# A graph network kernel: tiles moved to one place modulo 512 bytes, and a warm-up that reads a constant

## The chip, the cores and the metric

The kernel runs on one core of a Trainium2 chip. The metric is the device time in microseconds. The median of three runs before the change is 86.47 us (86.47 to 86.63).

## What is computed

Two layers of a graph network on 256 nodes with 512 features and 4096 edges (src, dst, weight):

```
h = relu(layernorm(x))
x = x + normalise(adjacency + identity) @ (h @ W0) + bias0
h = relu(layernorm(x))
xn = layernorm(h) * gamma + beta
T0 = xn;  T1 = prop(T0);  Tk = 2 prop(Tk-1) - Tk-2     (k = 2, 3, 4)
g = sum over k of Tk @ cheb_W[k].T + cheb_b
x = x + xn @ lin_W.T + lin_b + leaky(g)
```

The adjacency of the first layer has a 1 wherever an edge exists; prop() of the second is a product with the weighted adjacency, scaled on both sides with the inverse root of the degree. Everything is float32.

## The kernel before, in words

**Precision by two parts.** Each float32 operand is split into a high part (rounded to the format that TensorE reads at full pace, F32R) and a low part, the remainder. A product is then three products: high by high, low by high, high by low. That is why there are t_hi and t_lo (the transposed activations, stationary), w_hi and w_lo (the weights, moving), sup_hi, sup_lo, b_hi, b_lo (the recurrence's terms, moving) and p_hi, p_lo (the propagation matrix, stationary).

**TensorE's order.** The program of TensorE (from L656) is written out by hand and fixes the order: 12 warm-up products that nobody reads (L672); the counts of edges from one-hot rows (L660, 256 columns, bf16), with the transposes of u between them (L678); x @ W0 (L708, L733) and its product with the adjacency (L763); the weighted adjacency from 32 chunks of edges (weighted(), L749, two products of 512 columns for each chunk), broken up by the transposes and by the first Chebyshev weights; the remaining weights (z_first, z_second, z_low: L708 and L797), the spread of the inverse roots (L837), and four propagations of 12 products (L827), with the next weights between them as cover; then the linear layer (L708 for the first half of the nodes, L815 for the second). The recurrence is evaluated backwards, so weight s = 1 is cheb_W[4].

**Slots.** W_SLOT = [0, 1, 0, 1, 2, 3, 0] says which of four weight buffers each product uses: slots 0 and 1 are tiles of their own, slots 2 and 3 lie over the one-hot tile, which is free by then. b_hi and b_lo have two buffers: sup_hi and sup_lo for the first and third propagation, b_hi1 and b_lo1 for the second and fourth.

**Places in SBUF.** sb() allocates tile after tile. The program's places, in bytes of a partition, are 35008 for t32, 39104 for t_hi, 43200 for t_lo, 63680 for w_hi0, 96448 for sup_hi, 104640 for adj: all 192 modulo 512, as their sizes are multiples of 512. Behind them lie iota, warm (256 bf16, 512 bytes, at 108224), eye, ones_r (110272, also 192 modulo 512), a number of small tiles, and pad_edges (32 bytes). Then comes the memory of the edges: onehot at 114432, wdst_r at 147200, src_r at 212736, and over it, once the edges are used up, w_hi2 and w_hi3, w_lo2 and w_lo3, p_hi, p_lo, diag_hi, diag_lo, b_hi1, b_lo1: all 256 modulo 512. So a product of t_hi and w_hi2 has its two operands 64 bytes apart in this sense, as has one of p_hi and sup_hi; one of t_hi and w_hi0, or of src_r and wdst_r, or of p_hi and b_hi1, hasn't.

**The warm-up.** VectorE's first instruction clears warm (L397), and TensorE waits for that (L670) before its first product. The tile serves as both operands. The language keeps a few constants in SBUF, among them a bf16 1.0 of one element in each partition, which GpSimd writes ahead of a barrier of all engines (L888).

Of the kernel before, what the change touches and what calls it, by code (L numbers as in the profile page):

```python
# [22 lines left out]
F32 = mybir.dt.float32  # L23
F32R = mybir.dt.float32r
BF16 = mybir.dt.bfloat16
# [4 lines left out]
P = 128  # L30
N = 256
# [29 lines left out]
def build(nc, x, edges, edge_w, w0, wt, cols, rows, out):  # L61
    ctx = ExitStack()
    with ctx:
        def sb(name, shape, dt, where=ctx):
            return where.enter_context(nc.sbuf_tensor(name, shape, dt))

        def sem(name):
            return ctx.enter_context(nc.semaphore(name))
# [16 lines left out]
        adj = sb("adj", [P, NH, N], F32R)  # L85
        iota_i = sb("iota_i", [P, N], I32)
        iota = sb("iota", [P, N], BF16)
        warm = sb("warm", [P, N], BF16)
        eye = sb("eye", [P, P + N], F32)
        ones_r = sb("ones_r", [P, P], F32R)  # L90
        half_neg = sb("half_neg", [P, NH], F32)
# [24 lines left out]
        dinv_m2 = sb("dinv_m2", [P, NH], F32)  # L116


        sb("pad_edges", [P, 8], F32)
        edge_mem = ExitStack()  # L120
        onehot = sb("onehot", [P, EC // QUAD, 2, QUAD, N], BF16, edge_mem)
        wdst_r = sb("wdst_r", [P, EC, 2, N], F32R, edge_mem)
# [26 lines left out]
        sup_ps, aw_ps = pair_c, pair_d  # L149
# [14 lines left out]
        iota_made, iota_cast, eye_clear, eye_made, onesr_made, half_made = (sem(n) for n in (  # L164
            "iota_made", "iota_cast", "eye_clear", "eye_made", "onesr_made", "half_made"))
        edges_cast, ew_hi_made, ew_ready = sem("edges_cast"), sem("ew_hi_made"), sem("ew_ready")
        warm_made = sem("warm_made")
        onehots = sem("onehots")

        wdst_hi, wdst_lo, wdst_lo_act = sem("wdst_hi"), sem("wdst_lo"), sem("wdst_lo_act")  # L170
# [29 lines left out]
        @block.sync  # L200
        def _(sp):
            sp.dma_start(ed_i[:], edges).then_inc(in_edges, 16)
            for h in range(NH):
                sp.dma_start(x_sb[:, h], x[h * P:(h + 1) * P, :]).then_inc(in_x[h], 16)
            sp.dma_start(ew[:], edge_w).then_inc(in_ew, 16)
            w0_rows = w0.rearrange("(c p) f -> p c f", p=P)
            sp.dma_start(raw[:, 0, 0:PC], w0_rows[:, 0:PC]).then_inc(in_w0_first, 16)
            sp.dma_start(raw[:, 0, PC:DC], w0_rows[:, PC:DC]).then_inc(in_w[0], 16)
            sp.wait_ge(in_w0_first, 16)
            sp.wait_ge(in_w[0], 16)  # L210
            sp.dma_start(row_bias[:, 0:1], rows[:, 0:1]).then_inc(in_bias0, 16)
            sp.dma_start(col_gb[:], cols).then_inc(in_cols, 16)
            for s in range(1, NW):
                if s >= RAW:
                    sp.wait_ge(wlo_made, PIECE * (s - RAW + 1))
                sp.dma_start(raw[:, s % RAW],
                             wt[s - 1].rearrange("(c p) f -> p c f", p=P)).then_inc(in_w[s % RAW], 16)
                if s == RAW:
                    sp.dma_start(row_bias[:, 1:3], rows[:, 1:3]).then_inc(in_bias1, 16)
            for n, (h, span) in enumerate(OUT_PARTS):  # L220
                sp.wait_ge(res_made, n + 1)
                sp.dma_start(out[h * P:(h + 1) * P, span], res[:, h, span]).then_inc(out_done, 16)
            sp.wait_ge(out_done, 16 * len(OUT_PARTS))
# [170 lines left out]

        @block.vector
        def _(dve):
            nc.vector.memset(warm[:], 0.0).then_inc(warm_made, 1)  # L397
            dve.wait_ge(iota_made, 1)
            nc.vector.tensor_copy(iota[:], iota_i[:]).then_inc(iota_cast, 1)
            dve.wait_ge(in_edges, 16)  # L400
# [256 lines left out]
        def _(pe):  # L657
# [9 lines left out]
                    mm = count_chunk(c, c == 0, c == EC - 1)  # L667
                return mm

            pe.wait_ge(warm_made, 1)  # L670
            for _ in range(WARM_MATMULS):
                nc.tensor.matmul(aw_ps[0][:, 0:N], warm[:, 0:P], warm[:], start=True, stop=True)  # L672


            def turn(h, ready, done):
# [46 lines left out]
            for h in range(NH):  # L722
                for q in range(NH):
                    mm = nc.tensor.matmul(deg_ps[:, 2 * h:2 * h + 2], adj[:, q, h * P:(h + 1) * P], ones_r[:, 0:2],  # L724
                                          start=q == 0, stop=q == NH - 1)
# [4 lines left out]
            for h in range(NH):  # L730
                for c in range(DC):
                    pe.wait_ge(wlo_made, c // PC + 1)
                    mm = nc.tensor.matmul(sup_ps[h][:], t_hi[:, c, h * P:(h + 1) * P], w_lo[0][:, c],  # L733
                                          start=False, stop=c == DC - 1)
# [24 lines left out]
            for q in range(NH):  # L759
                for part, made, tile in ((0, suphi_made, sup_hi), (1, suplo_made, sup_lo)):  # L760
                    pe.wait_ge(made, q + 1)
                    for h in range(NH):
                        mm = nc.tensor.matmul(agg_ps[h][:], adj[:, q, h * P:(h + 1) * P], tile[:, q],  # L763
                                              start=part == 0 and q == 0, stop=part == 1 and q == NH - 1)
# [129 lines left out]
```

## Time and profile before

| | |
|---|---|
| median of 3 runs | 86.47 us |
| the profiled execution | 86.51 us |
| its span, first to last instruction | 84.7 us |
| TensorE busy | 81.1 us (96%) |
| VectorE busy | 65.9 us (78%) |
| ScalarE busy | 48.1 us (57%) |
| GpSimd busy | 9.7 us (11%) |

Times in the rows are microseconds from the start of the span unless marked ns. PE is TensorE's matmul, PEld its load of the stationary operand (which overlaps the product before), DVE is VectorE, ACT ScalarE, POOL GpSimd, SP SyncE; L708 is line 708 of the kernel. Products are pipelined: a product's own duration is longer than the time from one start to the next.

### The profile page before, as it was taken

To read this page: it belongs to the slowest core of one execution; us is meant where nothing else is said; L and a number is where in the kernel's file an instruction comes from. 1 tells how busy PE (TensorE), PEld (TensorE's weight loads), DVE (VectorE), ACT (ScalarE), POOL (GpSimd) and SP (SyncE) were. 2 spreads that over 40 slices of the span, in tenths; PEclk is the share of its full clock that TensorE was granted. 3 is DMA by queue.
4 is the path that set the end of the run, shared out by engine and by line. 5 is a ranking of instruction groups with operands and counts; after the bars stand their busy time and mean duration, and the time that the engine had idled before them with its cause. 6 is when DMAs were issued, how large, how long until landed. Compare 5 with 4: busy or idle time off the path is not lost.

```text
span 84.7 us, 1182 instructions
## 1 busy us (share of the span) xinstructions
PE 81.1 (96%) x398; PEld 65.3 (77%) x398; DVE 65.9 (78%) x113; ACT 48.1 (57%) x92; POOL 9.7 (11%) x20
## 2 busy tenths in 40 slices
PE   5999999999999999999999999999999999999970
PEld 3679877784887788888888888888788888888960
DVE  3799998997995899999999057690587598796670
ACT  6194999778799799999900190740545220220400
POOL 6100333440026202000000030000000000000000
PEclk9999999999999999999999999999999999999999
DMA  0885189999999972999600860003910000000033
GB/s 15 255 263 228 19 165 334 397 402 398 393 389 421 426 261 87 225 376 313 249 5 7 250 239 0 0 0 77 374 44 8 0 0 0 0 0 0 0 124 124
DMA packets 6805, 14.54 MB, mean 172 GB/s; under 512 B 784, under 2 KB 1040, under 8 KB 6800
## 3 DMA queue, kind: packets, MB, share of 16 engines
q1 hardware_dynamic: 5152, 9.23, 34.9%
q0 software_dynamic: 1648, 5.24, 17.8%
q8 instruction: 3, 0.05, 0.2%
q14 instruction: 2, 0.02, 0.1%
HBM read 9.75 MB, written 0.52 MB: 121 GB/s over the span
## 4 chain that ended last, share of the span: by engine, by line
PE 96%; DVE 1%; issue 0%
PE bank L708 30%; PE bank L749 17%; PE bank L827 13%; PE bank L797 11%; PE bank L660 10%; PE bank L815 3%; PE bank L672 3%; PE bank L763 3%; PE bank L678 2%; PE bank L733 2%; PE bank L724 1%; DVE res L654 1%; PE bank L837 0%; DVE warm L397 0%
## 5 line engine op out<-in xcount | busy, mean ns | idle before, releaser
L440 DVE TENSOR_TENSOR w_lo<-raw,w_hi 128x1024 fp32r<-128x1024 f32 x14 | 16.4, 1218 | 0.0
L749 PE MATMUL bank<-wdst_r,src_r 128*128 128x512 f32 x64 | 15.4, 392 | 0.0
L303 ACT ACTIVATE wdst_r<-onehot,ew_hi 128x256 fp32r<-128x256 bf16 x32 | 13.9, 500 | 0.0
L749 PEld LDWEIGHTS bank<-wdst_r,src_r 128*128 128x128 f32 x64 | 11.9, 188 | 2.5
L708 PE MATMUL bank<-w_hi,t_hi 128*128 128x512 f32 x52 | 13.5, 397 | 0.0
L708 PE MATMUL bank<-w_hi,t_lo 128*128 128x512 f32 x52 | 13.2, 394 | 0.0
L708 PEld LDWEIGHTS bank<-w_hi,t_lo 128*128 128x128 f32 x52 | 9.7, 188 | 2.2
L708 PEld LDWEIGHTS bank<-w_hi,t_hi 128*128 128x128 f32 x52 | 9.5, 188 | 2.2 <-issue 0.3
L295 ACT ACTIVATE w_hi<-raw 128x1024 fp32r<-128x1024 f32 x10 | 10.0, 1052 | 1.2 <-DMA raw<-wt 1.2
L797 PE MATMUL bank<-w_lo,t_hi 128*128 128x512 f32 x40 | 10.0, 391 | 0.0
L411 DVE TENSOR_TENSOR onehot<-iota,ed 128x512 bf16<-128x512 bf16 (+1 forms) x14 | 9.8, 762 | 0.0
L660 PE MATMUL bank<-onehot 128*128 128x256 bf16 x64 | 9.0, 300 | 0.0
L797 PEld LDWEIGHTS bank<-w_lo,t_hi 128*128 128x128 f32 x40 | 7.4, 188 | 1.6
L660 PEld LDWEIGHTS bank<-onehot 128*128 128x128 bf16 x64 | 6.7, 107 | 1.8 <-issue 0.3
L427 DVE TENSOR_TENSOR wdst_r<-onehot,ew_lo 128x1024 fp32r<-128x1024 bf16 (+1 forms) x6 | 6.5, 1126 | 0.0
L243 POOL DMA_DIRECT2D src_r<-onehot x6 | 3.9, 654 | 18.2 <-PE bank L749 10.7
L303 ACT ACTIVATE wdst_r<-onehot,ew_lo 128x256 fp32r<-128x256 bf16 x10 | 4.7, 496 | 0.0
L388 ACT ACTIVATE b_hi<-b_mem 128x512 fp32r<-128x512 f32 x2 | 1.3, 633 | 5.2 <-DVE b_mem L548 5.2
L376 ACT ACTIVATE a_lo<-bank 128x256 f32<-128x256 f32 x2 | 0.7, 382 | 6.0 <-PE bank L749 6.0
L672 PE MATMUL bank<-warm 128*128 128x256 bf16 x12 | 2.7, 415 | 1.1 <-DVE warm L397 1.1
L393 ACT ACTIVATE leaky<-act_out 128x512 f32<-128x512 f32 x2 | 1.3, 632 | 4.2 <-DVE act_out L635 4.2
L366 ACT ACTIVATE b_mem<-bank 128x512 f32<-128x512 f32 x2 | 1.2, 600 | 4.3 <-PE bank L827 4.3
(114 smaller groups left out, 109.9 us busy)
## 6 DMA issues: line engine op xcount, KB each, us to landing
raw<-wt SPq DMA_DIRECT2D x6, 1024.0 KB, 6.2
src_r<-onehot POOLq DMA_DIRECT2D x2, 1024.0 KB, 10.1
src_r<-onehot POOLq DMA_DIRECT2D x4, 512.0 KB, 5.2
raw<-w SPq DMA_DIRECT2D x2, 512.0 KB, 5.8
w_hi<-wt POOLq DMA_DIRECT2D x1, 1024.0 KB, 10.4
x_sb<-x SPq DMA_DIRECT2D x2, 256.0 KB, 2.9
row_bias<-rows SPq DMA_DIRECT2D x1, 512.0 KB, 12.2
row_bias<-rows SPq DMA_DIRECT2D x1, 256.0 KB, 2.7
```

The lines of the kernel that those rows point to most:

```text
L243: pool.dma_start(src_r[:, at:at + count].rearrange("p (g c) n -> p g c n", c=QUAD), onehot[:, first // QUAD:(first + count) // QUAD, 0]).t ...
L295: nc.scalar.activation(w_hi[slot][:, part], raw[:, s % RAW, part], ACT.Copy).then_inc(whi_made, 1)
L303: nc.scalar.activation(wdst_r[:, c, part], onehot[:, c // QUAD, 1, c % QUAD], ACT.Copy, scale=scale[:, c:c + 1]).then_inc(made, 1)
L411: return nc.vector.tensor_tensor(rows_out.rearrange("p r (m t) -> p r m t", t=2), nodes, ends.unsqueeze(2).broadcast_to(pairs), ALU.is_equal)
L427: nc.vector.tensor_tensor(wdst_r[:, chunks, 1], onehot[:, first // QUAD, 1, at:at + count], ew_lo[:, chunks].unsqueeze(2).broadcast_to([P, ...
L440: nc.vector.tensor_tensor(w_lo[slot][:, part], raw[:, s % RAW, part], w_hi[slot][:, part].bitcast(F32), ALU.subtract).then_inc(wlo_made, 1)
L660: mm = nc.tensor.matmul(count_ps[q][:, 0:N], onehot[:, c // QUAD, 1, c % QUAD, q * P:(q + 1) * P], onehot[:, c // QUAD, 0, c % QUAD], star ...
L672: nc.tensor.matmul(aw_ps[0][:, 0:N], warm[:, 0:P], warm[:], start=True, stop=True)
L708: mm = nc.tensor.matmul(ps[h][:], (t_hi, t_lo)[a][:, c, h * P:(h + 1) * P], (w_hi, w_lo)[w][slot][:, c], start=first and n == 0 and j == 0 ...
L749: mm = nc.tensor.matmul(aw_ps[m][:], src_r[:, c % SRC_RING, m * P:(m + 1) * P], wdst_r[:, c].rearrange("p t n -> p (t n)"), start=c == 0, ...
L797: mm = nc.tensor.matmul(ps[h][:], t_hi[:, c, h * P:(h + 1) * P], w_lo[slot][:, c], start=False, stop=done is not None and c == DC - 1)
L827: mm = nc.tensor.matmul(z_ps[k][h][:], pt[:, m, h * P:(h + 1) * P], bt[:, m], start=False, stop=n == 2 and m == NH - 1)
```

## The change

The tile warm, its semaphore, VectorE's clearing and TensorE's wait are dropped. The warm-up products read the constant bf16 1.0, repeated over 128 and 256 columns by an access pattern. The pad ahead of the edges' memory grows from 8 to 120 float32, so that all from onehot on lies 512 - 448 = 64 bytes lower.

```diff
-        warm = sb("warm", [P, N], BF16)
...
-        sb("pad_edges", [P, 8], F32)
+        sb("pad_edges", [P, 120], F32)
...
-        warm_made = sem("warm_made")
...
-            nc.vector.memset(warm[:], 0.0).then_inc(warm_made, 1)
...
-            pe.wait_ge(warm_made, 1)
+            one_p, one_n = (nc.const_aps.tensor(1.0, (P, width), BF16) for width in (P, N))
             for _ in range(WARM_MATMULS):
-                nc.tensor.matmul(aw_ps[0][:, 0:N], warm[:, 0:P], warm[:], start=True, stop=True)
+                nc.tensor.matmul(aw_ps[0][:, 0:N], one_p, one_n, start=True, stop=True)
```

## Rows read from the trace of the kernel before

**Rows 1.** The page: granted clock in 40 slices, and the chain's shares by engine.
```profile
PEclk9999999999999999999999999999999999999999
...
PE 96%; DVE 1%; issue 0%
```

**Rows 2.** The chain that ended last, in order: start us, us, what.
```profile
0.83 0.18 DVE warm L397
...
1.05 2.74 PE bank L672 x12
3.79 2.56 PE bank L660 x12
...
8.74 2.69 PE bank L660 x24
...
35.81 3.63 PE bank L708 x16
39.43 1.81 PE bank L797 x8
41.25 7.29 PE bank L749 x32
...
52.50 1.85 PE bank L797 x8
54.35 3.73 PE bank L708 x16
58.08 2.80 PE bank L827 x12
60.88 1.85 PE bank L797 x8
62.73 1.83 PE bank L708 x8
64.56 2.73 PE bank L827 x12
67.29 1.83 PE bank L708 x8
...
70.96 2.79 PE bank L827 x12
73.76 2.75 PE bank L708 x12
76.51 2.76 PE bank L827 x12
```

**Rows 3.** The timeline of TensorE, from 40.9 to 43.4 and on to 48.2.
```profile
41.08 2.70 PE L749 MATMUL bank<-wdst_r,src_r 128*128 128x512 f32 x11
...
43.16 5.38 PE L749 MATMUL bank<-wdst_r,src_r 128*128 128x512 f32 x23
```

**Rows 4.** The timeline at the start and near 10.4 us; brackets: idle, releaser.
```profile
0.29 0.11 POOL L888 MEMSET const-bfloat16-1.0<- 128x1 bf16 x1
...
2.54 0.23 DVE L401 CAST ed<-ed_i 128x128 bf16<-128x128 int32 x1 [0.82 <-DMA ed_i<-edges]
...
10.37 0.22 PEld L660 LDWEIGHTS bank<-onehot 128*128 128x128 bf16 x3 [0.17 <-DVE onehot L411]
```

**Rows 5.** The timeline near 27.2, 31.8 and 34.0 us.
```profile
27.04 0.54 DVE L514 TENSOR_SCALAR u<-u,mv,rs 128x512 f32<-128x512 f32 x1
27.24 0.75 PEld L678 LDWEIGHTS bank<-eye,u 128*128 128x128 f32 x7 [0.25 <-issue]
...
31.05 0.68 DVE L534 TENSOR_TENSOR t_lo<-t,t_hi 128x512 fp32r<-128x512 f32 x1
...
31.79 0.38 PEld L708 LDWEIGHTS bank<-w_hi,t_lo 128*128 128x128 f32 x2
...
32.79 2.35 DVE L440 TENSOR_TENSOR w_lo<-raw,w_hi 128x1024 fp32r<-128x1024 f32 x2
```

**Rows 6.** The timeline of VectorE from 10 to 84 us: the last b_lo.
```profile
75.25 0.69 DVE L560 SCALAR_TENSOR_TENSOR b_lo<-b_mem,b_hi 128x512 fp32r<-128x512 f32 x1 [0.17 <-ACT b_hi L388]
```

## The prediction

> **What bounds the kernel now.** I read the page's chain of waits first: TensorE holds 96% of the span [rows 1], so what changes the end is the number of TensorE's products, the time from one to the next, or a wait in front of them. Then the same chain in order of time [rows 2], whose pieces follow each other without a hole. Each piece divided by its count is the pace of its products, since a piece ends where the next begins. All the 512-column products have the same shapes and the same kind of data, and still their paces differ:
>
> - 35.81 to 41.25: 24 products in 3.63 + 1.81 = 5.44 us, 226.7 ns each. Stationary t_hi or t_lo, moving w_hi0 or w_lo0: all at byte 192 modulo 512.
> - 54.35: 3.73 us for 16, 233.1 ns each. Stationary at 192, moving w_hi2 at 256.
> - 58.08 and 70.96: 2.80 and 2.79 us for 12, 233.3 and 232.5 ns each. Stationary p_hi or p_lo at 256, moving sup_hi or sup_lo at 192.
> - 62.73 and 67.29, and one more piece behind it with the same numbers: 1.83 us for 8, 228.8 ns each. Stationary 192, moving w_hi3 or w_lo3 at 256.
> - 41.25: 7.29 us for 32. Both operands at 256, entered from a 192/192 stretch. The timeline splits it: the first 11 span 2.70 us, so 10 steps take 2.70 - 0.39 (one product's own duration) = 2.31 us, 231 ns each; the last 23 span 5.38 us, 22 steps in 4.99 us, 226.8 ns each [rows 3]. So 256/256 is as good as 192/192 once it has settled, and what costs is the crossing: about 10 x 4.3 = 43 ns.
> - 73.76 and 76.51: 2.75 and 2.76 us for 12, 229.6 ns on average over the 24. Both have operands at one place (192/192, then 256/256), but each begins with a crossing.
>
> So the trace itself shows three prices: 226.7 ns settled at one place, about 233 or 229 ns with operands 64 bytes apart, and some 40 ns for each crossing.
>
> **The change, part by part.** *The places.* The dropped tile takes 512 bytes away, which leaves everything behind it where it was modulo 512; the wider pad adds 480 - 32 = 448. All from onehot on moves by -64, from 256 to 192, where t_hi, w_hi0, sup_hi and the others in front are already. No tile in front of iota moves at all. So from now on each 512-column product has both operands at 192 and each neighbour too: no 64-byte difference and no crossing is left.
>
> From 54.35 to 76.51 + 2.76 = 79.27 there are ten pieces (nine in [rows 2], and at 69.13 the like of 67.29) with 16 + 12 + 8 + 8 + 12 + 8 + 8 + 12 + 12 + 12 = 108 products, in 24.92 us. At 226.7 ns they take 24.48 us: 0.44 less. One thing stays: the two products with diag, just before 52.50, break the rhythm, and the 8 products behind them (52.50, 1.85 us, 231 ns each, all at 192) are still disturbed. The settling at 41.25 took ten products, so I leave two disturbed ones, 0.01 us, in the stretch. **Saved there: 0.43 us.**
>
> At 41.25 the crossing goes: **0.04 us.** It is carried on: the products with diag wait for VectorE's diagonal, and the chain that leads to it begins with the end of just these 32 products.
>
> What I count at nothing: before 34 us there are crossings as well, but waits stand behind them. The turn of u at 27.24 has its first load 0.25 us after the idle begins, and the second half of u is written by VectorE until about 27.58 (27.04 + 0.54), just as the fifth load wants it; the load for t_lo starts at 31.79, right behind the write of t_lo that ends at 31.05 + 0.68 = 31.73; the second half of w_lo for the first Chebyshev weight is the first of the two written from 32.79, so it ends near 34.0, and TensorE, which is at these products since about 33.8, needs it as the third, right after [rows 5]. These dates are VectorE's, which the places don't touch. Bounds: nothing, or 0.05 us for each of two crossings; I take nothing.
>
> *The warm-up.* The 12 products are 2.74 us at 1.05 and wait for VectorE's clearing of warm, ended at 0.83 + 0.18 = 1.01 [rows 2]. The constant is written at 0.29 + 0.11 = 0.40 [rows 4], so they can begin when VectorE does, at about 0.80, 0.25 us earlier. The next products need the first one-hot, and VectorE starts on that after the edges landed (its cast at 2.54, idle 0.82 us for that DMA) [rows 4]: dropping VectorE's clearing moves nothing of it. TensorE would be 0.25 us early until 10.37, where its load already idles 0.17 us for a one-hot [rows 4]; there the lead turns into a longer wait. **Worth: 0**; bounds 0.25 gained (D, below) and the loss of rival B. Semaphore and tile cost nothing else.
>
> *Late next.* When TensorE gets faster in the last stretch, its feeders' work starts earlier too, since it hangs on TensorE's own results; only the cover shrinks, by 12 or 16 products x 6 ns = 0.1 us at most. The tightest is b_lo in the fourth propagation: its second half is written until 75.25 + 0.69 = 75.94 [rows 6] and read by the sixth of that propagation's products, at 76.51 + 5 x 0.23 = 77.7. 1.7 us less 0.1 is ample.
>
> Sum: 0.43 + 0.04 = 0.47 us off the profiled execution's 86.51, whose span is 84.7 with 1.8 around it: 86.04. The median of the runs shown is 0.04 below that execution, so **86.0 us**. A difference of 0.2%, 0.17 us, is about what a measurement of this kernel can tell from no change.
>
> **The rivals.**
>
> *A. The place is not the cause.* The stationary load of the next product and the moving reads of this one don't meet, and the paces differ by something else, such as what the other engines write meanwhile; then the change moves nothing: 86.5. For it: 62.73 and 54.35 have the same pair of places, and 228.8 against 233.1 ns, so that the places alone don't fix the pace. Against it: the long stretches with 192/192 (24 products) and with settled 256/256 (22) both stand at 226.7 or 226.8, and not one of the pieces with two places does [rows 2, 3]. The Trainium skill (TensorE: Matmul & The Clock Gate, "What happens when you issue a matmul") has two independent SBUF read ports for the two operands, so that loading takes no bandwidth from the running product; by that rule the sum would be 0. I give A a tenth.
>
> *B. Slower: the high level of TensorE's clock comes later.* The page prints the full granted clock in all slices [rows 1], but the products tell the level: 256 columns every 2.56 / 12 = 213 ns at 3.79, which is 1.2 GHz, and 2.69 / 24 = 112 ns at 8.74, 2.4 GHz [rows 2]. TensorE had been at products without a break since 1.05. Should reading one repeated element, or a gap before the first one-hot, put the rise off, each further product at the low level costs 213 - 112 = 0.10 us. The earlier start covers 0.25 us. With the 0.47 of the places the whole is slower once 0.72 / 0.10, some 7 products, more run at the low level: a rise 1.5 us later. It rose here some time after 3.79 + 2.56 = 6.35. If it came only at 10.37, 4.0 us would hold 19 products where they held 36: 17 x 0.112 = 1.9 us behind, less 0.25: 86.04 + 1.65 = 87.7. Against it: the work begins earlier and there is no gap, since 12 x 0.213 = 2.56 us from 0.80 end at 3.36, and the first one-hot, begun when the cast ends at 2.77, would have to take 0.6 us to come after that.
>
> *C. Settles elsewhere.* Even operands at one place run at 229.6 ns over 73.76 to 79.27. If unsettled stretches came back on their own, 108 x 229.6 = 24.80: 0.12 saved, 0.16 with the other; 86.3.
>
> *D. The lead of the warm-up is kept.* If the one-hots came earlier for some reason, 0.25 more: 85.75.
>
> **How the numbers follow.** Forecast 0.70 (85.9 to 86.2, by the 0.05 of two crossings and of the settling); C 0.10; A 0.10; B and any other loss 0.07; D 0.03. The range leaves out A, B and D: 85.85 to 86.4. Faster by over 0.2%: 0.70 + 0.03 + half of C and a little, 0.79. Within 0.2%: A and the rest of C, 0.13. Slower: 0.08.
>
> **What would show it.** In the chain after: 108 wide products in about 24.5 us, 3.63 for 16 with w_hi2 instead of 3.73, 2.72 for 12 propagation products instead of 2.80; the 32 at 41 us in 7.25 instead of 7.29. The first product near 0.80, and the idle load before the fifth one-hot group longer by 0.25 with its date still 10.37. If the propagation stays at 2.8 us, the place isn't the cause. If the rise from 213 to some 110 ns comes later than 8 us, B is at work.

## The result, and the profile after

The changed kernel takes 86.08 us (median of 6 runs, 85.97 to 86.15) where the kernel before takes 86.47 (86.46 to 86.63, 6 runs): a ratio of 0.994, with a 95% interval of 0.9914 to 0.9967. That is 0.39 us faster, where 0.47 was forecast (from the profiled execution of 86.51 us). The profiled execution took 86.09 us, its span is 84.3.

The chain that ended last, in order of time, in the changed kernel (start us, us, what):

```profile
0.74 1.86 DMA ed_i<-edges
...
2.62 0.24 DVE ed L398
...
2.88 2.77 DVE onehot L408 x8
...
6.98 3.42 DVE onehot L408 x3
10.39 0.05 issue
10.44 1.05 PE bank L657 x8
...
34.08 1.81 PE bank L794 x8
...
41.34 7.25 PE bank L746 x32
...
52.54 1.83 PE bank L794 x8
54.37 3.63 PE bank L705 x16
58.00 2.72 PE bank L824 x12
...
62.53 1.81 PE bank L705 x8
64.34 2.72 PE bank L824 x12
...
70.69 2.72 PE bank L824 x12
73.41 2.72 PE bank L705 x12
76.13 2.72 PE bank L824 x12
78.85 2.88 PE bank L812 x24
```

Read it against [rows 2]. The last stretch of 108 wide products runs from 54.37 to 78.85, 24.48 us, where it took 24.92: every piece now has the 226.7 ns of the good ones. The piece at 41 us has 7.25 instead of 7.29, and the eight products behind the two with diag settle a little sooner (52.54, 1.83 instead of 1.85). From 34.08 on, 0.51 us are saved. Against it stands the head of the chain: up to 10.39 it is now a DMA and VectorE's one-hots, not TensorE, and at 34.08 the kernel is 0.09 us *later* than before (33.99 there). So 79.27 - 78.85 = 0.42 us are left, and that is the difference of the two profiled executions.

The loads of TensorE around 7 to 10 us in the changed kernel (in brackets: idle time before, and what ended it):

```profile
6.93 0.77 PEld L657 LDWEIGHTS bank<-onehot 128*128 128x128 bf16 x8 [0.66 <-DVE onehot L408]
...
9.30 0.77 PEld L657 LDWEIGHTS bank<-onehot 128*128 128x128 bf16 x8 [0.29 <-DVE onehot L408]
10.43 0.22 PEld L657 LDWEIGHTS bank<-onehot 128*128 128x128 bf16 x3 [0.36 <-DVE onehot L408]
```

TensorE comes early to three groups of one-hots, waits, and leaves 10.4 us no sooner than it did [rows 4]: 10.43 instead of 10.37.

### The profile page after: what moved, and what is told of

Read it like the earlier page. It is cut to its first block, busy times and chain, and to the rows that moved or that the text cites. A ratio compares the mean times of both kernels' runs of the same rounds, so it can differ in the third digit from the quotient of the medians.

```text
span 84.3 us, 1181 instructions
## 1 busy us (share of the span) xinstructions
PE 80.4 (95%) x398; PEld 63.7 (76%) x398; DVE 65.6 (78%) x112; ACT 48.0 (57%) x92; POOL 9.8 (12%) x20
## 4 chain that ended last, share of the span: by engine, by line
PE 85%; DVE 10%; DMA 2%; issue 0%
PE bank L705 30%; PE bank L746 17%; PE bank L824 13%; PE bank L794 11%; DVE onehot L408 9%; PE bank L812 3%; PE bank L657 3%; PE bank L760 3%; DMA ed_i<-edges 2%; PE bank L730 2%; PE bank L675 1%; PE bank L721 1%; DVE res L651 1%; PE bank L834 0%; DVE ed L398 0%
## 5 line engine op out<-in xcount | busy, mean ns | idle before, releaser
L705 PE MATMUL bank<-w_hi,t_hi 128*128 128x512 f32 x52 | 13.4, 395 | 0.0
L705 PE MATMUL bank<-w_hi,t_lo 128*128 128x512 f32 x52 | 13.1, 392 | 0.0
L705 PEld LDWEIGHTS bank<-w_hi,t_lo 128*128 128x128 f32 x52 | 9.7, 188 | 2.1
L705 PEld LDWEIGHTS bank<-w_hi,t_hi 128*128 128x128 f32 x52 | 9.5, 188 | 2.1 <-issue 0.3
L794 PE MATMUL bank<-w_lo,t_hi 128*128 128x512 f32 x40 | 9.9, 389 | 0.0
L794 PEld LDWEIGHTS bank<-w_lo,t_hi 128*128 128x128 f32 x40 | 7.4, 188 | 1.5
L657 PEld LDWEIGHTS bank<-onehot 128*128 128x128 bf16 x64 | 5.4, 98 | 3.5 <-DVE onehot L408 2.8
L669 PE MATMUL bank<-const-bfloat16-1.0 128*128 128x256 bf16 x12 | 2.7, 413 | 0.8 <-PEq L885 0.8
## 6 DMA issues: line engine op xcount, KB each, us to landing
src_r<-onehot POOLq DMA_DIRECT2D x2, 1024.0 KB, 11.4
```

The costliest lines, as they stand in the source:

```text
L657: mm = nc.tensor.matmul(count_ps[q][:, 0:N], onehot[:, c // QUAD, 1, c % QUAD, q * P:(q + 1) * P], onehot[:, c // QUAD, 0, c % QUAD], star ...
L669: nc.tensor.matmul(aw_ps[0][:, 0:N], one_p, one_n, start=True, stop=True)
L705: mm = nc.tensor.matmul(ps[h][:], (t_hi, t_lo)[a][:, c, h * P:(h + 1) * P], (w_hi, w_lo)[w][slot][:, c], start=first and n == 0 and j == 0 ...
L794: mm = nc.tensor.matmul(ps[h][:], t_hi[:, c, h * P:(h + 1) * P], w_lo[slot][:, c], start=False, stop=done is not None and c == DC - 1)
```

## The experiments

All times below are medians, with the ratio to the kernel before on the same chip and its 95% interval. The kernel before took 86.54 us beside the places alone, the warm-up alone, the common shift and 256 bytes; 86.53 beside the two edits of the one-hots and the two of the warm tile; 86.50 beside the distances of 128, 192, -64 and -32 bytes.

### The places alone, and the warm-up alone

The places alone, on the kernel before (warm is moved into memory that the edges use much later):

```diff
-        warm = sb("warm", [P, N], BF16)
...
-        sb("pad_edges", [P, 8], F32)
+        sb("pad_edges", [P, 120], F32)
...
         res = sb("res", [P, NH, D], F32)
+        warm = sb("warm", [P, N], BF16)
```

> The kernel before with the places of the change alone: warm, its clearing and TensorE's wait stay (the tile now lies in memory that the edges use much later), the pad grows to 120, so that onehot and all behind it are at 192 modulo 512. If the places are the cause, this has the whole gain: propagation pieces of 12 products in 2.72 us, the 32 at 41 us in 7.25, and 85.95 to 86.1 us; the clock's rise stays near 6.6 us. If the gain came from the warm-up, it stays at 86.5.

Measured: 86.11 us, 0.9952 (0.9936 to 0.9968), propagations in 2.72, and the 108 products from 54.30 to 78.78, 24.48 us: the whole gain.

```profile
54.30 3.63 PE bank L708 x16
57.93 2.72 PE bank L827 x12
...
78.78 2.88 PE bank L815 x24
```

The warm-up alone, on the changed kernel:

```diff
-        sb("pad_edges", [P, 120], F32)
+        sb("pad_edges", [P, 8], F32)
```

> The changed kernel with the pad back at 8, so that the edges' memory is at 256 modulo 512 as before: only the warm-up on the constant is left of the change. By the working of the prediction nothing: 86.4 to 86.6 us, propagation again 2.80 us for 12, the first product near 0.78, and a longer idle load before the one-hots near 10.4. If the lead were kept, 86.2. It also shows whether the clock's rise at 3.6 us, where it was 6.6, belongs to the constant or the earlier start, or is chance.

Measured: 86.49 us, 0.9995 (0.9978 to 1.0012): nothing. Its chain has the old prices again:

```profile
54.46 3.68 PE bank L705 x16
58.14 2.80 PE bank L824 x12
...
71.00 2.79 PE bank L824 x12
...
79.30 2.88 PE bank L812 x24
```

79.30 - 54.46 = 24.84 us. The first of these pieces took 3.73 before and 3.68 here, with the same places: a product can settle at 229 or at 233 ns with operands apart.

The first experiment also tells of the clock, for it starts as the kernel before does. TensorE's timeline, first the kernel before, then the places alone:

```profile
3.59 2.76 PE L660 MATMUL bank<-onehot 128*128 128x256 bf16 x12
```

```profile
3.59 1.74 PE L660 MATMUL bank<-onehot 128*128 128x256 bf16 x12
5.60 0.63 PE L678 MATMUL bank<-eye,u 128*128 128x128 f32 x4 [0.27 <-ACT u L313]
```

The same twelve products with the same start take 2.76 us in one and 1.74 in the other: in the first all run at the low level of 1.2 GHz (213 ns each), in the second most at 2.4 GHz. In the kernel before the rise came after 6.35 us [rows 2]. In the places alone two or three of the twelve products at 213 ns and the others at some 110 make up the 1.74 us, so by this estimate it rose near 4.1, and not near 6.6 as was expected. The kernel before with its one-hots made in fours (below) has the same warm-up at the same place, too, and runs its first eight products of L661 in 1.51 us, where eight at the low level take 1.7. So the date moved by some 2 us with the same start; the profiled execution of the kernel before had a late one. In the changed kernel it came early as well, and that is why TensorE waits for one-hots there. In these profiles none of this reaches the end, because the one-hots hold TensorE until 10.3 to 10.4 anyway.

### Is it the place itself, or the distance?

All operands together by 64 bytes:

```diff
-        sb("pad_front", [P, 8], F32)
+        sb("pad_front", [P, 24], F32)
```

> The changed kernel with 64 bytes more in the pad in front of t32, so that all operands of wide products move together, from 192 to 256 modulo 512. If only the distance between the operands counts, all pieces stay at 226.7 ns a product and the time at 86.0 to 86.15. If 192 itself were the good place, up to 86.5 or more.

Measured: 86.07 us, 0.9943 (0.9921 to 0.9965), with 2.72 for each propagation. The distance between the operands counts, not where they are.

Then the distance was changed, by pad_edges alone (120 in the changed kernel). Of the 108 products, 72 have one operand in the edges' memory and one in front of it (L705 and L794 with w_hi2, w_lo2, w_hi3 or w_lo3, L824 with sup_hi or sup_lo); the distance concerns these, called mixed here. The other 36 have both operands on one side of the pad.

> The changed kernel with a pad of 56: the edges' memory lies 256 bytes from t_hi and the others modulo 512, the farthest there is. If the load and the moving reads meet less the farther apart they are, the mixed products (t_hi with w_hi2, p_hi with sup_hi) could be faster than 226.7 ns, towards 216, and the kernel 85.6. If the distance costs in proportion (64 bytes: 6 ns), they take about 250 ns and the kernel some 87.5. If the place is not the cause, 86.1 to 86.5.

> The changed kernel with a pad of 24: the edges' memory lies at 320 modulo 512, 128 bytes from t_hi and the others. At 64 bytes the mixed products cost 229 to 233 ns, at 0 and at 256 bytes 226.7. If what matters is the distance modulo 256, this is the middle and as bad as 64 or worse: propagation of 12 in 2.80 us or more, 86.5. If it matters modulo 128, it is as good as 0: 2.72 us, 86.1.

> The changed kernel with a pad of 40: the edges' memory at 384 modulo 512, 192 bytes from the others. By a period of 128 or 256 this is like 64 bytes on one side or the other: mixed products at 229 to 233 ns, 86.4 to 86.5. If only distances of 64 in one direction cost, 86.1.

> The changed kernel with a pad of 104: the edges' memory at 128 modulo 512, 64 bytes below the others, where it was 64 above before. If the two directions are alike (the order of stationary and moving turned round gives 233 both ways in the kernel before), 86.4 to 86.5, with the propagation of 12 at 2.80 us. By a period of 256 it is the same as 192 above, by 128 the same as 64 above.

> The changed kernel with a pad of 112: the edges' memory at 160 modulo 512, 32 bytes below the others. If the cost follows the distance in steps of its size, half of the 64-byte price: mixed products at 228 to 230 ns, 86.2 to 86.3. If only whole lines of 64 bytes count, 226.7 ns and 86.1, or the full 233.

| pad | distance of the edges' memory from t_hi, modulo 512 | median us | ratio (95%) | the 108 products, us | the 72 mixed ones, us |
|---|---|---|---|---|---|
| 120 (changed) | 0 | 86.08 | 0.994 (0.9914 to 0.9967) | 24.48 | 16.32 |
| 56 | 256 | 86.11 | 0.9946 (0.9928 to 0.9963) | 24.48 | 16.32 |
| 8 (warm-up alone) | 64 | 86.49 | 0.9995 (0.9978 to 1.0012) | 24.84 | 16.61 |
| 24 | 128 | 86.58 | 1.0006 (0.9978 to 1.0034) | 24.99 | 16.77 |
| 40 | 192 | 86.60 | 1.0012 (0.9982 to 1.0041) | 24.95 | 16.75 |
| 104 | -64 | 86.59 | 1.0001 (0.9982 to 1.0021) | 24.96 | 16.76 |
| 112 | -32 | 86.70 | 1.0017 (0.9991 to 1.0043) | 25.04 | 16.78 |

The chain at 256 bytes:

```profile
54.41 3.63 PE bank L705 x16
58.04 2.72 PE bank L824 x12
...
78.89 2.88 PE bank L812 x24
```

At 128 bytes:

```profile
54.45 3.72 PE bank L705 x16
58.18 2.80 PE bank L824 x12
60.97 1.86 PE bank L794 x8
62.84 1.86 PE bank L705 x8
...
79.44 2.88 PE bank L812 x24
```

At -32 bytes:

```profile
55.22 3.73 PE bank L705 x16
58.94 2.79 PE bank L824 x12
61.73 1.87 PE bank L794 x8
```

256 bytes are as good as 0, to the hundredth of a microsecond in every piece of this stretch, the crossings included. The others all cost something, and nearly the same: the mixed products take 232.6 to 233.1 ns on average at 128, 192, -64 and -32 bytes, and 230.7 at 64 (231.7 in the kernel before). At 64 some pieces have a lower pace, as 1.83 us for 8 [rows 2] where 128 bytes have 1.86. So of the expectations "in proportion to the distance" falls (it wanted 87.5 at 256 bytes), "modulo 128" falls (it wanted 86.1 at 128), "better the farther apart" falls (nothing went below 226.7), and "half the price at 32 bytes" falls. Of the expectation for 32 bytes its last alternative stands, the full price. What is left is a distance that is a multiple of 256 bytes, of which 0 and 256 were tried. The crossings cost no fixed sum: the last two pieces of 12, each entered by a crossing, take 2.75 and 2.76 us in the kernel before [rows 2], but 2.73 each at 128 bytes, and 2.72 without a crossing. The change's 512 is enough and more than is needed. (The -32 and the 192 kernel's profiled executions are some 0.8 and 0.7 us late from the start on: the chain of the one begins with the landing of the first weights, below, that of the other with the landing of the edges' weights at 6.05. The table takes the length of a stretch behind that.)

### What binds the start, once TensorE is early

VectorE's one-hots made four chunks at a time from the second group on, on the changed kernel and on the kernel before:

```diff
-            for c in range(2 * QUAD):
+            for c in range(QUAD):
                 onehot_chunk(c)
+            onehot_quad(1)
```

> The changed kernel with VectorE's one-hots made four chunks at a time already from the second group on: one instruction of 1.17 us in place of four of 0.346, 0.21 us less on VectorE before 10.4 us. If the lead of the warm-up only waits for one-hots there, as the changed profile's chain says, the load that ended its wait at 10.44 ends it at about 10.23, and all behind follows: 85.85 to 85.95 us. If something else binds TensorE at 11 us (ScalarE's w_hi and t_hi), 86.05.

> The same edit of the one-hots on the kernel before, without any part of the change. There TensorE came to 10.37 only 0.05 us ahead of the one-hot, with the clock's rise at 6.6: by that, 0.05 us gained, 86.4 to 86.5. If the clock rises as early as in the other runs (3.6 to 5.3 us), TensorE has time there and the gain is 0.2: 86.25 to 86.3.

Measured: 86.10 us on the changed kernel (85.88 to 86.95 in 12 runs), which has 86.08 without it; and 86.71 on the kernel before, 1.003 (1.0014 to 1.0046), which is slower. By the medians no faster version came of it. The first one's runs are spread, though: six of the twelve took 85.88 to 86.06 us, the others 86.14 to 86.95, and the profiled one 86.27. The chain of that slower execution shows what held it:

```profile
10.27 1.05 PE bank L658 x8
11.32 0.07 issue
11.39 1.16 PE bank L706 x4
```

The one-hots were there 0.17 us earlier (10.27 against 10.44), as expected, and then TensorE met the next bound: the product of 11.4 us needs w_hi, and ScalarE rounds it only after the DMA of the weights. ScalarE's timeline in the same run:

```profile
8.27 1.06 ACT L277 ACTIVATE w_hi<-raw 128x1024 fp32r<-128x1024 f32 x1 [1.50 <-DMA raw<-w]
...
10.19 1.06 ACT L277 ACTIVATE w_hi<-raw 128x1024 fp32r<-128x1024 f32 x1
```

The second half ends at 11.25, 0.14 us before the product, as it does with 32 bytes (11.88 and 12.02). The first half waits for a landing that changes from execution to execution: ScalarE starts on it at 7.99 us in the kernel before, 7.69 in the changed one, 8.27 here and 8.90 with 32 bytes, where the chain shows the DMA as the head. Whether the six faster runs had an early landing and kept the 0.17 us isn't known, as none of them was profiled. The head with 32 bytes:

```profile
2.59 6.29 DMA raw<-w
8.88 0.02 issue
```

In the kernel before with this edit, the profile has an idle time of 0.54 us on VectorE at 30.2 (0.1 without the edit), between the writing of t and that of t_lo, with all its inputs there; the chain puts 0.48 of it down to issue. What it waits for was not found.

### Why is the head of the chain later?

> The changed kernel, but VectorE's clearing of a warm tile and TensorE's wait for it are back; the products still read the constant, the places are those of the change. In four profiles without clearing and wait the cast of the edges starts at 2.62 to 2.65 us, in two with them at 2.52 to 2.54. If TensorE's early start (or the missing clearing) puts it off, it is back at 2.53 and the kernel at 85.95 to 86.05. If reading the constant does it, or chance, 2.62 again and 86.1.

> The changed kernel with VectorE's clearing alone back; nobody waits for it, so TensorE starts at 0.77. If the 0.1 us at the cast of the edges comes from VectorE's shorter program, the cast is back at 2.53 and the time at 85.95 to 86.05; if it comes from TensorE's earlier start, it stays at 2.62 and 86.1.

Their edits on the changed kernel; the tile warm, now behind res, and its semaphore are back in both, and the last line is in the first alone:

```diff
+            nc.vector.memset(warm[:], 0.0).then_inc(warm_made, 1)
             dve.wait_ge(iota_made, 1)
...
+            pe.wait_ge(warm_made, 1)
```

Measured: 86.10 us, 0.9948 (0.9936 to 0.996), with the cast at 2.57; and 86.15 us, 0.9962 (0.9947 to 0.9977), with the cast at 2.52 (its profiled execution took 86.42, as ScalarE's w_hi came late there: the product of L707 starts at 11.50). That looked like the missing clearing, but the kernel before with quads, which has clearing and wait, starts the cast at 2.65, and the 192-byte kernel, which has neither, at 2.55. Over all profiles the cast starts at 2.52, 2.54, 2.57 and 2.65 where TensorE waits for the clearing, and between 2.52 and 2.67 in the ten where it doesn't, eight of them at 2.62 or more. The medians of all kernels with the good places agree within 0.08 us (86.07 to 86.15), whatever their warm-up. Whether the 0.1 us is the warm-up's doing stays open.

## Why the prediction came out as it did

- **The price of the places: right.** 108 products at 226.7 ns were to take 24.48 us and took 24.48. The two disturbed products that were left in (0.01) were not there. The crossing at 41 us: 0.04 forecast, 7.29 to 7.25 measured. Beside them the piece behind the products with diag gave another 0.02, but in the other kernels with the good places it takes 1.83 to 1.85 us, so that this can be chance.
- **The crossings: right in sum, too simple in kind.** "Some 40 ns for each crossing" doesn't fit a row of the prediction's own: the propagation at 64.56 is entered from another distance and takes 2.73 us, 0.01 more than settled. The sum for the last stretch didn't rest on it, as it took all 108 products to 226.7 ns.
- **The condition was read too narrowly.** The prediction took one place modulo 512 for the condition. The trace of before has only the distances 0 and 64 and couldn't tell; 256 bytes apart is just as good.
- **Crossings before 34 us: no gain, right.** Load dates there follow VectorE, as worked out from [rows 5]; with the later head the load for t_lo begins at 31.88 instead of 31.79.
- **The warm-up: worth nothing, right, with a wrong date.** "With its date still 10.37" was 10.43, and the load before it idled 0.36 us and not 0.17 + 0.25. The step that failed took the landing of the edges as fixed, from one execution (cast at 2.54; 2.62 after). The profiled execution was forecast at 86.04 and took 86.09: the later head cost 0.09 us at 34.08, and what lies behind saved 0.51 instead of 0.47. Why the edges landed later stays open, as above; it may be the single execution.
- **Rival A** falls, as far as it says that the place is not the cause: over seven distances, with everything else the same, the pad alone turns the pieces. Its support, 228.8 against 233.1 ns for the same pair of places, is explained only as far as this: with operands apart a sequence has more than one pace, and one and the same piece took 3.73 us in the kernel before and 3.68 in the warm-up alone. The Trainium skill's two independent read ports (TensorE: Matmul & The Clock Gate, "What happens when you issue a matmul") don't mean that the places are free of charge: the measurement decides, 226.7 against 233 ns.
- **Rival B** did not happen. The rise came sooner, not later, and it moves by some 2 us between profiles without any change of the start. The argument against B had no gap before the first one-hot; in the changed kernel the load there waits 0.35 us for VectorE and its product starts at 3.36, where 12 products at 213 ns from 0.77 would end by 3.33. So there was a gap, of well under 0.1 us, and the rise came early all the same. The prediction's working made it seem near the brink: with the late rise TensorE reached the one-hots only just in time. In the other profiles it has a few tenths to spare.
- **Rival C** did not happen: the 229.6 ns at 73.76 in the kernel before were the price of crossings, and without them these 24 products take 2.72 + 2.72 us.

That the load of the next stationary tile and the moving reads of the running product meet in SBUF is argued, not shown: no run took one of them away. The pad also moves what VectorE, ScalarE and the DMAs write, relative to what TensorE reads, and no run tells this apart. What speaks for the pair of operands is that in the kernel before the propagation at 64.56, with both at 256, takes 2.73 us in the midst of mixed pieces.

## What to carry to other kernels

When equal products of TensorE differ by a few per cent from piece to piece, divide the pieces of the chain by their counts and put the places of their operands beside them. Try to place tiles that TensorE reads together at a distance that is a multiple of 256 bytes; a pad does it, and it also spares the disturbed products at a change between groups (up to ten, 0.04 us here). A head start for an engine is worth nothing where it meets another engine's result: look for the first wait behind it before counting it.

## What the runs showed of the hardware

- Products of 512 columns in F32R, with a new stationary tile for each: 226.7 ns if stationary and moving tile lie 0 or 256 bytes apart modulo 512, 229 to 234 ns (means of pieces) at 32, 64, 128 and 192 bytes. The price is not in proportion to the distance: 32 bytes cost as much as 128, and 64 a little less.
- A sequence that is disturbed (by a wait, other shapes, a change of the distance) takes up to ten products until it is back at 226.7: in the kernel before 231 ns on average over ten at 41.08, and 231 over all eight at 52.50. In the propagation at 64.56 the disturbance costs 0.01 us only.
- The rise of TensorE's clock from 1.2 to 2.4 GHz came at dates some 2 us apart in profiles with the same start. Where it is late, twelve products of 256 columns take 2.76 us instead of 1.74.
- ScalarE begins on the weights of the first DMA between 6.9 and 8.9 us in the fourteen profiles. At 8.90 the DMA, not TensorE, is the head of the chain, and that execution took 87.52 us where the median of its kernel is 86.70.
